# Audio-tower kernel: expert sum folded by matrix products, gamma applied ahead of the variance, new instruction order

## The edit

The fold is no longer a transpose. `zsum`, as the stationary operand, is multiplied with two 64x64 identities stacked on the 128 partitions (`eye2`, 64 columns more in the array `late`), which transposes and adds the halves at once; `ot` then takes one addition instead of two. In the last group the fourth pair isn't added on GpSimd: the fold has a second part, which multiplies its `zt` with `eye2` into the same accumulation. In the group norm VectorE multiplies the centred values by gamma in a pass of its own right after the sum of squares, and the pass that multiplies by the reciprocal deviation adds beta as well, so that the separate addition of beta is gone. The scheduler gets the new tasks, other durations for some, and wholly new weights (`RANKED` from 1.746 to 13.009), so that the order on all engines and the fillers may differ.

```diff
-        add("fold", g, "pe", 0, 0.45, ("sum", "pool", PAIRS - 1))
-        add("fold", g, "dve", 0, 0.8, ("fold", "pe", 0))
+        last = g == GROUPS - 1
+        add("fold", g, "pe", 0, 0.6, ("sum", "pool", PAIRS - 1 - last))
+        if last:
+            add("fold", g, "pe", 1, 0.6, ("fold", "pe", 0), ("sum", "dve", PAIRS - 1))
+        add("fold", g, "dve", 0, 0.42, ("fold", "pe", 1 if last else 0))
...
-RANKED = 1.746
+RANKED = 13.009
...
-                halves = Y[:, 1, :].rearrange("p (b k c) -> p b k c", b=GB, k=2)
-                mchain.link(dve.tensor_tensor(ot(g)[:, :, :], halves[:, :, 0, :], h2(g)[:, :, :], ALU.add))
-                dve.tensor_tensor(ot(g)[:, :, :], halves[:, :, 1, :], ot(g)[:, :, :], ALU.add).then_inc(s["ot"], 1)
+                dve.tensor_tensor(ot(g)[:, :, :], Y[:, 1, 0:GB * C].rearrange("p (b c) -> p b c", b=GB), h2(g)[:, :, :],
+                                  ALU.add).then_inc(s["ot"], 1)
...
                     dve.tensor_reduce(sqs(g)[:, :], ysq(g)[:, :, :], AX, ALU.add).then_inc(s["sqs"], 1)
+                    dve.tensor_tensor(yc(g)[:, :, :], yc(g)[:, :, :], stem_row("gamma"), ALU.mult).then_inc(s["yg"], 1)
...
                     dve.wait_ge(s["grstd"], g + 1)
+                    dve.wait_ge(s["yg"], g + 1)
                     for b in range(GB):
                         ins = dve.scalar_tensor_tensor(yc(g)[:, b, :], yc(g)[:, b, :], grstd(g)[:, b:b + 1],
-                                                       stem[:, STEM["gamma"]:STEM["gamma"] + C], ALU.mult, ALU.mult)
+                                                       stem[:, STEM["beta"]:STEM["beta"] + C], ALU.mult, ALU.add)
                     chain.link(ins)
-                    chain.link(dve.tensor_tensor(yc(g)[:, :, :], yc(g)[:, :, :], stem_row("beta"), ALU.add))
...
-            def fold(g, _):
-                pe.wait_ge(s["zadd"], PAIRS * (g + 1))
-                for b in range(GB):
-                    ins = pe.transpose(Y[:, 1, P * b:P * b + P], zsum(g)[:, P * b:P * b + P], ident)
-                ins.then_inc(s["folded"], 1)
+            def fold(g, k):
+                eye2 = late[:, LATE["eye2"]:LATE["eye2"] + C]
+                last = g == GROUPS - 1
+                if k == 0:
+                    pe.wait_ge(s["zadd"], PAIRS * (g + 1) - last)
+                    for b in range(GB):
+                        ins = pe.matmul(Y[:, 1, C * b:C * b + C], zsum(g)[:, P * b:P * b + P], eye2, start=(b == 0),
+                                        stop=not last, skip_group_check=True)
+                else:
+                    pe.wait_ge(s["z"], PAIRS * (g + 1))
+                    for b in range(GB):
+                        ins = pe.matmul(Y[:, 1, C * b:C * b + C], zt[:, 1, P * b:P * b + P], eye2, start=False,
+                                        stop=True, skip_group_check=True)
+                if k == 1 or not last:
+                    ins.then_inc(s["folded"], 1)
```

More of the change, by code:

```diff
@@ L83 @@
          ("route", 0, "T", "dve", 0), ("route", 3, "U", "dve", 3)]
-PREP = [("act", 0, 2.51, [("stage", "act", 1)]), ("dve", 0, 0.71, ["act0"]), ("pe", 0, 1.3, ["act0"]),
+PREP = [("act", 0, 1.99, [("stage", "act", 1)]), ("dve", 0, 0.71, ["act0"]), ("pe", 0, 1.3, ["act0"]),
         ("pe", 1, 0.27, ["dve0"]), ("dve", 6, 0.53, ["pe1"]), ("pe", 2, 0.38, ["dve6"]),
[3 rows of a table removed]
[L90 to L109, removed]
[4 rows of a table removed]
[L114 to L118, removed]
[3 rows of a table added]
+        ("act", 5, 2.4, ["act4"])] + [("pool", 5 + k, 1.25, ["act5"] if k == 0 else [f"pool{4 + k}"]) for k in range(4)]
@@ new lines @@
+URGENT = {("conv", "pool", 0): 63.7, ("down", "pe", 0): -3.1, ("fold", "dve", 0): -36.9, ("fold", "pe", 0): 38.9,
+          ("prep", "act", 0): -86.1, ("prep", "act", 1): -22.7, ("prep", "act", 4): -0.1, ("prep", "act", 5): -4.7,
+          ("prep", "dve", 0): -8.2, ("prep", "dve", 1): -68.6, ("prep", "dve", 2): -81.1, ("prep", "dve", 3): 35.1,
+          ("prep", "dve", 4): -9.5, ("prep", "dve", 6): 16.9, ("prep", "dve", 7): 385.6, ("prep", "pe", 0): 1.6,
+          ("prep", "pe", 1): 4.2, ("prep", "pe", 2): 18, ("prep", "pe", 3): 30.7, ("prep", "pe", 4): 215.4,
+          ("prep", "pool", 5): 13, ("prep", "pool", 6): 12.9, ("prep", "pool", 7): 7, ("prep", "pool", 8): -1.4,
+          ("route", "act", 1): 43.2, ("route", "dve", 0): -100.7, ("route", "dve", 2): -22.1,
+          ("route", "dve", 3): -93.8, ("route", "pe", 0): -6.2, ("route", "pe", 3): 19, ("spread", "sp", 0): 9.5,
+          ("stage", "act", 1): 13.1, ("stage", "act", 6): -96.1, ("stage", "act", 7): -31.3,
+          ("stage", "act", 8): -99.1, ("stage", "act", 9): 3.2, ("stage", "act", 10): -73.6,
+          ("stage", "act", 11): -61.9, ("stage", "act", 14): -37.9, ("stage", "act", 15): -45,
+          ("stage", "act", 17): -47.1, ("stage", "act", 20): -34, ("stage", "act", 21): -50.1,
+          ("stage", "dve", 0): 26.5, ("stage", "dve", 1): -10.5, ("stage", "dve", 2): -41.8,
+          ("stage", "dve", 4): -32.1, ("stage", "dve", 5): -38, ("stage", "dve", 6): -77.5,
+          ("stage", "dve", 7): -93.8, ("stage", "dve", 9): -1, ("stage", "dve", 10): -4, ("stage", "dve", 12): -42.5,
+          ("stage", "dve", 13): -18, ("stage", "dve", 15): 3.2, ("stage", "dve", 16): -51.3,
+          ("stage", "dve", 19): -31.7, ("stage", "dve", 20): 14.7, ("stage", "pe", 0): 6.1,
[4 rows of a table added]
+          ("stage", "pool", 3): -2.6, ("stage", "pool", 4): -2.4, ("stage", "pool", 5): -69.6,
+          ("stage", "pool", 6): -15.9, ("stage", "pool", 8): 24.7, ("stage", "pool", 12): -56,
+          ("stage", "pool", 13): -37.7, ("stage", "pool", 14): -16.1, ("stage", "pool", 15): -13.9,
+          ("stage", "pool", 16): -4.6, ("sum", "dve", 0): 5.8, ("sum", "pool", 0): -38.7, ("up", "act", 0): -14,
+          ("up", "pe", 0): 291.5}
@@ L188, in tasks @@
             add("sum", g, "dve", j, 0.8, ("down", "pe", 2 * j + 2), ("spread", "sp", j + 1), pair("pool", j - 2), pair("dve", j - 1))
-            add("sum", g, "pool", j, 1.2, ("sum", "dve", j), ("down", "act", 0), pair("pool", j - 1))
-        add("fold", g, "pe", 0, 0.45, ("sum", "pool", PAIRS - 1))
-        add("fold", g, "dve", 0, 0.8, ("fold", "pe", 0))
+            if g < GROUPS - 1 or j < PAIRS - 1:
+                add("sum", g, "pool", j, 1.2, ("sum", "dve", j), ("down", "act", 0), pair("pool", j - 1))
+        last = g == GROUPS - 1
[3 more added lines that the diff above has]
+        add("fold", g, "dve", 0, 0.42, ("fold", "pe", 1 if last else 0))
         if g > 0:
@@ L300 @@
 SCAN, N_SCAN = columns([("w1s", FF // 2), ("w1p", E * FF // 2)])
-LATE, N_LATE = columns([("w1s", FF), ("w1p", E * FF), ("fc2", 2 * C), ("w2s", 2 * C), ("w2p", E * 2 * C)])
+LATE, N_LATE = columns([("w1s", FF), ("w1p", E * FF), ("fc2", 2 * C), ("w2s", 2 * C), ("w2p", E * 2 * C), ("eye2", C)])
 def constants():
@@ L454, in build @@
             hi_head hi_rest scaled_rest lo_head lo_rest last_tap conv0 conv_rest
-            stage_step ysum mean yc ysq sqs var gve grstd vv1 rr1 rr0 nr0 nb0 xa xh1 xl1 xt1_ps xT1 q_ps qT rot_ps
+            stage_step ysum mean yc ysq sqs yg var gve grstd vv1 rr1 rr0 nr0 nb0 xa xh1 xl1 xt1_ps xT1 q_ps qT rot_ps
             oh pool_ps pooled pt_ps pT kv_ps kbd vbd scores ssub sexp et_ps eT pv_ps r rb
@@ L1287, in lay_out @@
         "wr": both(a["L0_ffn_Wr"]), "kv": both(a["L0_attn_kv_w"]),
-        "w1s": both(a["L0_ffn_W1s"]), "w1p": both(a["L0_ffn_W1p"].transpose(1, 0, 2)),
+        "eye2": np.tile(np.eye(C), (2, 1)), "w1s": both(a["L0_ffn_W1s"]), "w1p": both(a["L0_ffn_W1p"].transpose(1, 0, 2)),
         "fc2": by_feature(a["L0_attn_fc2_w"]), "w2s": by_feature(a["L0_ffn_W2s"]), "w2p": by_feature(a["L0_ffn_W2p"]),
```

## The computation

```python
# x: (16, 256, 64); a group of the kernel is 4 batches, 128 tokens each after the strided convolution
y  = conv(x, w, stride=2) + b
yn = (y - mean) * rsqrt(var + 1e-3) * gamma + beta        # mean, var over (time, channel)
h  = where(yn > 0, yn, alpha * yn)
h  = h + attention_block(layernorm(h))                    # clustered keys, 8 heads, then an MLP
# mixture of experts on z = layernorm(h): 8 experts, the two best of each token weighted
shared = gelu(z @ W1s + b1s) @ W2s + b2s
priv   = gelu(einsum('bsd,edf->bsef', z, W1p) + b1p) @ W2p + b2p
out    = h + shared + einsum('bsed,bse->bsd', priv, mask)
```

## Baseline

| | before |
|---|---|
| time, median of 3 | 181.86 us (181.14 to 181.87) |
| profiled execution | 182.84 us, span of its core 181.1 us |
| busy, TensorE / VectorE / ScalarE / GpSimd | 159.9 / 120.3 / 107.6 / 89.2 us |
| chain that ended last, share of TensorE / VectorE / GpSimd | 64% / 16% / 8% |
| mean granted TensorE clock | 0.943 |

### Profiler output for the unedited kernel

The page is one execution under the profiler, slowest core; times in us unless marked ns, Lnnn a source line. Parts: engine busy times, 40 slices in busy tenths (PEclk is TensorE's granted clock), DMA queues, the critical chain, the costliest instruction groups (busy, mean ns, idle before and its releaser), DMA issues.

```text
span 181.1 us, 3055 instructions
## 1 busy us (share of the span) xinstructions
PE 159.9 (88%) x974; PEld 96.6 (53%) x974; DVE 120.3 (66%) x416; ACT 107.6 (59%) x177; POOL 89.2 (49%) x117
## 2 busy tenths in 40 slices
PE   0999498889997949999999999999999999999951
PEld 0988496778985937642545653356563352332210
DVE  0567998989466998974999997238988127641221
ACT  2031153405397336986967986895997866767630
POOL 6599497675069944148345416515512515600540
PEclk9999969995589996999999999999999999999996
DMA  5998000000000000005100001610000440003401
GB/s 144 397 436 302 0 2 0 0 2 4 0 2 0 4 0 0 2 4 181 54 0 0 4 0 36 204 27 4 0 0 5 148 117 0 0 5 145 119 0 29
DMA packets 7439, 10.75 MB, mean 59 GB/s; under 512 B 2784, under 2 KB 4832, under 8 KB 7296
## 3 DMA queue, kind: packets, MB, share of 16 engines
q1 hardware_dynamic: 7280, 10.23, 16.5%
q10 hardware_dynamic: 144, 0.33, 0.9%
HBM read 9.97 MB, written 0.59 MB: 58 GB/s over the span
## 4 chain that ended last, share of the span: by engine, by line
PE 64%; DVE 16%; POOL 8%; ACT 3%; DMA 3%; issue 3%; POOLq 1%; ACTq 1%
PE Y L1110 19%; PE H L1050 10%; PE H L1051 8%; PE H L1258 6%; PE Tb L1201 4%; DMA x_taps<-in_xp_dram 3%; PE Tb L1221 3%; DVE yc L911 3%; PE S L1180 3%; POOL prod L563 2%; PE Ub L1058 2%; POOL zsum L590 1%; PE Ub L1170 1%; PE Y L1117 1%; DVE zt L879 1%
## 5 line engine op out<-in xcount | busy, mean ns | idle before, releaser
L664 ACT ACTIVATE g_ring<-H,early,w_inv 128x512 f32<-128x512 f32 x72 | 54.3, 776 | 20.4 <-PE H L1051 17.7
L1258 PE MATMUL H<-ones_mean 128*128 128x128 f32 x210 | 34.8, 326 | 4.5 <-POOLq L554 4.5
L1110 PE MATMUL Y<-g_ring,late 128*64 128x512 f32 x144 | 38.4, 616 | 0.1
L577 POOL TENSOR_TENSOR rr<-vv,nhalf 128x4 f32<-128x4 f32 x16 | 16.6, 1039 | 36.8 <-DVE vv L986 18.0
L1258 PEld LDWEIGHTS H<-ones_mean 128*128 128x128 f32 x210 | 31.8, 235 | 5.2 <-POOLq L554 4.5
L590 POOL TENSOR_TENSOR zsum<-zsum,zt 128x512 f32<-128x512 f32 x16 | 20.4, 1274 | 23.2 <-DVE zt L879 23.0
L1050 PE MATMUL H<-xT,w_hi 128*128 128x512 f16 x72 | 27.8, 386 | 0.5 <-ACT g_ring L664 0.3
L1051 PE MATMUL H<-xT,w_lo 128*128 128x512 f16 x72 | 27.3, 379 | 0.0
L879 DVE SCALAR_TENSOR_TENSOR zt<-Y,early,mbc 128x512 f32<-128x512 f32 x16 | 12.0, 747 | 16.2 <-DMA mbc<-mask_dram 8.9
L1050 PEld LDWEIGHTS H<-xT,w_hi 128*128 128x128 f16 x72 | 7.5, 104 | 24.6 <-issue 22.1
L1110 PEld LDWEIGHTS Y<-g_ring,late 128*64 128x64 f32 x144 | 7.3, 135 | 14.6 <-issue 12.4
(11 more groups left out here) (169 smaller groups left out, 279.5 us busy)
## 6 DMA issues: line engine op xcount, KB each, us to landing
mbc<-mask_dram SPq DMA_DIRECT2D x32, 128.0 KB, 2.9
x_taps<-in_xp_dram SPq DMA_DIRECT2D x4, 640.0 KB, 9.9
late<-in_late_dram SPq DMA_DIRECT2D x1, 1792.0 KB, 11.8
scan<-in_scan_dram SPq DMA_DIRECT2D x1, 576.0 KB, 8.2
out_dram<-ot SPq DMA_DIRECT2D x4, 128.0 KB, 2.6
early<-in_early_dram SPq DMA_DIRECT2D x1, 391.0 KB, 7.3
stem<-in_stem_dram ACTq DMA_DIRECT2D x1, 320.0 KB, 4.1
mask_dram<-maskT SPq DMA_DIRECT2D x4, 16.0 KB
```

The lines of the kernel that those rows point to most:

```text
L577: pool.tensor_tensor(out_ap, in_ap, exponent, ALU.pow).then_inc(s[done], 1)
L664: act.activation(g_ring[:, n % 4, :], H[:, n % 2, :], ACT.Gelu, bias=early[:, col:col + 1], scale=w_inv[:, 4:5] if shared else w_inv[:, 5: ...
L1110: ins = pe.matmul(Y[C * half:C * half + C, bank_, :], w, g_ring[:, (CHUNKS * g + n) % 4, :], start=opens, stop=(k == 0 or not opens), skip ...
L1258: pe.matmul(H[:, 0, 0:P], ones_mean[:, :], ones_mean[:, :], start=True, stop=True)
```

## On the chip

The edit cost 1.5% of the run time.

| | before | changed |
|---|---|---|
| median of 9 runs each | 181.7 us (180.54 to 183.08) | 183.88 us (183.05 to 185.8) |
| ratio | | 1.0147, 95% interval 1.0115 to 1.0179 |
| profiled execution, span | 182.84 us, 181.1 us | 183.97 us, 182.2 us |
| busy, TensorE / VectorE | 159.9 / 120.3 us | 160.1 / 122.7 us |

The forecast was 178.6 us, faster; 183.88 us lies above its range. The profiled execution of before was 1.1 us slower than the median of before, so that the two traces differ by less than the medians.

A forecast was written before the change was run, and what follows sets the result against it. Chains of short steps at start and end, and TensorE between 72 and 174 us, were taken to set the time. Savings of 1.9 and 0.8 us gave about 179.2, the order's 0.6 gave 178.6 us, range 175.6 to 181.0.

The forecast's parts named there:

- the order could win or lose at the start alone: Before the first chunk: TensorE work of later groups moves ahead, bounded by 4.4 us idle; 0.6 us gain.
- 29.40 of 30.00 us busy: Middle stretch, between first chunk and end: TensorE hardly idles and sets the pace, so later groups save nothing after 72 us.
- The strongest way to the other side: Before the first chunk: later groups' VectorE steps go first, chunk some 3.5 us later, 182.7 us; chance of slower 0.08.
- the shorter end: After the last zt: a fold of 0.66 us and one addition end 1.14 us after it instead of 3.03; 1.9 us saved.
- 0.8 us were forecast: First group's norm: beta's addition of 0.84 us leaves the chain, gamma's pass runs while VectorE waits; 0.8 us saved.
- 2.7 us for the steps: End and start together: 1.9 us from the fold and 0.8 us from the group norm, giving about 179.2 us.

## Review

### Why the prediction was wrong

**The main cause: the new order of the instructions.** With the new fold and group norm but the order of before, the kernel took 180.33 us, 0.71% faster than before (interval 0.26% to 1.16%). With the old fold and group norm but the new order it was 2.7% slower (1.6% to 3.7%; four runs of 185.5 to 188.54 us). Both together gave 183.88 us, 1.47% slower. The prediction said that the order could win or lose at the start alone, and gave it 0.6 us in its favour: this is the step that failed most. The order cost about 3.6 us (183.88 against 180.33 us for the same steps; 4.0 us by the two ratios). The TensorE clock is no rival for it: over the changed kernel's runs the granted clock was 0.95 to 0.989 on the mean, over those of the kernel before 0.943 to 0.97.

**How the order costs it.** The traces of the new steps in the two orders have the same instructions but for four filler products, and can be set against each other. The new one starts its first chunk 2.40 us later (71.9 against 69.5 us), and TensorE then has 2.44 us less to do until the last product (100.86 against 103.30 us busy). This is what the prediction weighed, work moved ahead of the first chunk, and in the sum it came out even. What it didn't weigh is TensorE's idle time between the first chunk and the last: 4.54 us against 1.14 us. These 3.40 us are the loss, by the account of the two traces. The prediction took from "29.40 of 30.00 us busy" that TensorE sets the pace after 72 us; that is so only for an order in which each step's input is there when TensorE comes to it. In the changed trace it stood 1.08 us at 75 us until a later group's normalised rows were ready for their transposes, and the products of a chunk followed right behind; with chunk products put ahead of that step, this wait was gone.

**The strongest way to the other side was named, with the wrong link to the time.** It said that VectorE steps of later groups would stand ahead of the first group's, the first chunk would start 3.5 us later, and the time would be 182.7 us. VectorE did so: the first group's last rows waited 5.0 us behind others' steps, and the chunks started 2.40 us later than with the same steps in the old order. That 182.7 us lie near the measured 183.88 us is luck in part: in the traces the later start was paid back, and the idle time that makes the loss wasn't in that sum. With those rows drawn forward, so that the first chunk came 1.5 us earlier, the time rose to 188.07 us; TensorE then waited 2.00 us for the second group's rows, which came 4 us later, and some 1.7 us of the rise are a lower clock, an estimate from 10 us at a granted 0.83. So no run here won time by an earlier first chunk, but none moved it alone.

**What stays open.** Which turns of the order make the idle time isn't settled. With TensorE's turns swapped at four of its waits, the idle time fell by 0.65 us and the median by 0.57 us, which is not clear of no change; other waits took their place. So that less idle time gives the loss back is argued from the two traces, and no run shows it. In a first run with the first chunk's rows drawn forward the idle time even fell, to 3.38 us, and the time was 2.9% above that of before, as the chunks began at a granted clock of 0.50. How much of the steps' 0.7% is their own is open too: three runs of before with a mean clock of 0.97 took 180.16 to 180.40 us, and three with the new steps in the old order at 0.971 took 180.03 to 180.64 us.

**The fold: the shorter end came, its price was mis-sized.** The prediction put a fold by products at the 0.66 us of a fold by transposes. It takes 1.10 us: eight weight loads of 192 ns instead of four of 140 ns for four blocks. So the end is 1.41 us shorter instead of 1.9. And the three folds among the chunks weren't counted at all; with the new fold in the old order TensorE is busy 0.83 us more there. With the fold alone changed the kernel took 180.8 us against 181.25, ratio 0.9976 (0.993 to 1.0021).

**The group norm: 0.8 us were forecast, some 0.3 to 0.5 us came.** Adding it to the fold took the median from 180.8 to 180.33 us, with intervals that overlap; the first group's norm ended 0.28 us earlier, counted from its squares. The addition of beta did go, and the new pass by gamma did fit in where VectorE waited. But the pass that makes the output of the norm moved into the time of a GpSimd pass and took 0.84 us instead of 0.42, and the pass by gamma made the GpSimd pass beside it 0.90 us long instead of 0.73, ahead of the reciprocal deviation, which GpSimd makes behind it. The Trainium skill, GPSIMD Engine Reference, section Specifications, has GpSimd and VectorE share their SBUF interfaces, with contention where VectorE reads two inputs from SBUF; the trace agrees, 0.84 against 0.42 us for the same pass. The prediction took the length of the removed pass for the gain, without looking at what ran on GpSimd at that time.

So of 2.7 us for the steps some 0.9 us came with the order of before (181.25 against 180.33 us), and the new order turned that into a loss. In the new order the steps seem to be worth more: it is 2.7% slower than before without them and 1.47% with them, though the two intervals just overlap.

### What to carry to other kernels

Where a change comes with a new order of everything, the order is a change of its own, with a spread larger than what the steps are worth: here orders of the same steps took from 180.3 to 193.0 us, the slowest of them at a lower clock among the chunks too. Price the two apart, and for an engine that is "always busy" ask whether every input will still be there when its turn comes. And a product in place of a transpose isn't cheaper because it has fewer columns (here 1.10 us for 64 against 0.66 us for 128): count its weight loads, and count all places where it stands, not only the one on the path at the end.

### What was not expected of the hardware

A VectorE pass over 128x256 f32 with two tensor inputs took 0.42 us alone and 0.83 to 0.84 us beside a GpSimd pass, so that taking a pass of 0.83 us out of such a row made the row only 0.45 us shorter (3.54 against 3.99 us from the first pass by the reciprocal deviation to the end of h). A four-block f32 transpose of 128x128 took 0.66 us and the product with a 64-column identity 1.10 us. And in the first run that was to draw the first chunk forward, TensorE was busy for 2.46 of the 6.00 us from 60 to 66; from 66 to 74 us the granted clock was 0.50, the lower of its two levels (1.2 GHz), and the chunk products took 0.63 us instead of 0.38.
